# Three probability buffers, the values' product one chunk later, the mask earlier in VectorE's order, five output slots

## The diff under test

The probabilities get a third buffer (PT), PV of a chunk is placed after S of the next but one, directly behind it and without fill between them, and the mask of a chunk stands directly behind S of the next chunk (on VectorE: ahead of that chunk's fill). The last mask, PV and end of a step move into the next step. To make room, the slots of x for the output go from six to five, so the weights' slabs cycle through seven and five slots in place of eight and six, and a small matrix of the start (disha) is put in y's buffer.

```diff
-NXC = 6
+NXC = 5
...
+    held = [("mask", s - 1, 4 * nchunks(s - 1) - 1), ("PV", s - 1, 4 * nchunks(s - 1) - 1), ("end", s - 1, 3)]
+    if s == ns:
+        return held + [("ymul", s - 1, 3)] + fill
...
-    take(9, tensor=6)
+    if s + 1 < ns:
+        take(9, tensor=6)
+    if s > 0:
+        o += held
     for c in range(4 * n):
         past += wide[c]
         upto = total * past / (span * pace)
         if c + 1 < 4 * n:
             o.append(("S", s, c + 1))
-        if c % n >= 4 * t or c % n == 0:
-            take(upto, tensor=4)
-        o.append(("PV", s, c))
-        if c % n == n - 1:
-            o.append(("end", s, c // n))
-        if c + 1 < 4 * n:
-            take(upto, vector=2)
-            o.append(("mask", s, c + 1))
-            take(upto)
-        if c == 0:
-            o.insert(o.index(("S", s, 1)) + 1, ("mask", s, 0))
-        if c % n == 0 and c > 0:
-            o.append(("ymul", s, c // n - 1))
-    o += fill[i:]
-    o.append(("ymul", s, 3))
-    return o
+        if c == 0 and s > 0:
+            o.append(("ymul", s - 1, 3))
+        if c > 0:
+            o.append(("PV", s, c - 1))
+            if c % n == 0:
+                o.append(("end", s, c // n - 1))
+            if c % n == 1 and c > n:
+                o.append(("ymul", s, c // n - 1))
+        o += [("mask", s, c)] if c + 1 < 4 * n else []
+        take(upto)
+    return o + fill[i:]
...
-    PT = sb("PT", [128, 2 * 4 * T], BF16)
+    PT = sb("PT", [128, 3 * 4 * T], BF16)
...
-    SLAB = [4 + k % 8 for k in range(24)] + [6 + k % 6 for k in range(8)]
+    SLAB = [4 + k % 7 for k in range(24)] + [6 + k % 5 for k in range(8)]
...
-            if e >= 2:
-                K.wait_ge(act, "act", "pe_done", ("PV",) + CHUNKS[e - 2])
+            if e >= 3:
+                K.wait_ge(act, "act", "pe_done", ("PV",) + CHUNKS[e - 3])
```

More of the change, by code:

```diff
@@ L190, in _plan, with nchunks @@
     ns = bpc * nt
+    def nchunks(m):
+        return 4 * (m % nt) + 4
     behind = [k for n in (_behind_of(s, nt, ns) if s >= 0 else []) for k in _behind(n)]
     fill = _split(_weave(_ahead(s + 1, ns) if s + 1 < ns else [], behind))
-    if not 0 <= s < ns:
+    if s < 0:
         return fill
+    held = [("mask", s - 1, 4 * nchunks(s - 1) - 1), ("PV", s - 1, 4 * nchunks(s - 1) - 1), ("end", s - 1, 3)]
+    if s == ns:
+        return held + [("ymul", s - 1, 3)] + fill
     t = s % nt
@@ L325, in _lay_down @@
     y4 = y_sb.ap().rearrange("p (b g t) -> p b g t", b=3, g=4)
-    PT4 = PT.ap().rearrange("p (b r t) -> p b r t", b=2, r=4)
+    PT4 = PT.ap().rearrange("p (b r t) -> p b r t", b=3, r=4)
+    disha = y_sb.bitcast(F32)
     PS3 = PS.ap().rearrange("p (b w) -> p b w", b=8)
@@ L410, in slab @@
                 *K.up("xin%d" % SLAB[k], ("slab", k), 16))
-        sy.dma_start(out=x_sb[:, 11 * 1024:12 * 1024], in_=d_disha2).then_inc(*K.up("disha_in", 0, 16))
+        sy.dma_start(out=disha[:, 0:1024], in_=d_disha2).then_inc(*K.up("disha_in", 0, 16))
         sy.dma_start(out=consts[:], in_=d_consts).then_inc(*K.up("const_in", 0, 16))
@@ L676, in values @@
                                2048 * kt + 512 * (c % 4) + 128 * g + 32 * r + 32],
-                          PT4[:, e % 2, r, off:], start=first, stop=last, tile_position=(0, 32 * r))
+                          PT4[:, e % 3, r, off:], start=first, stop=last, tile_position=(0, 32 * r))
             for r in range(4):
-                mm = pe.matmul(PS[32 * r:32 * r + 32, 2560 + off:3072], ones[:, 0:32], PT4[:, e % 2, r, off:],
+                mm = pe.matmul(PS[32 * r:32 * r + 32, 2560 + off:3072], ones[:, 0:32], PT4[:, e % 3, r, off:],
                                start=first, stop=last, tile_position=(0, 32 * r))
@@ L915, in mask @@
                 e = chunk_no[n, i]
-                sq = PT4[:, e % 2, :, 128 * c:128 * c + 128]
+                sq = PT4[:, e % 3, :, 128 * c:128 * c + 128]
                 K.wait_ge(dve, "dve", "act_done", ("exp", n, i))
@@ L972, in dve_prog @@
             m = x_sb[:, 1024 * (3 + c):1024 * (4 + c)]
-            dve.tensor_tensor(m, m, x_sb[:, 11 * 1024:12 * 1024], ALU.add).then_inc(*K.up("dve_done", ("mesum", c)))
+            dve.tensor_tensor(m, m, disha[:, 0:1024], ALU.add).then_inc(*K.up("dve_done", ("mesum", c)))
         K.wait_ge(dve, "dve", "small_in", 0)
@@ L1035, in probs @@
                 K.wait_ge(act, "act", "pool_done", ("bexp", n))
-            if e >= 2:
-                K.wait_ge(act, "act", "pe_done", ("PV",) + CHUNKS[e - 2])
+            if e >= 3:
+                K.wait_ge(act, "act", "pe_done", ("PV",) + CHUNKS[e - 3])
             b = 4 * (n % 2) + g
-            act.activation(PT4[:, e % 2, :, off:], PS3[:, 0:4, off:], AF.Exp, bias=bexp[:, b:b + 1]).then_inc(
+            act.activation(PT4[:, e % 3, :, off:], PS3[:, 0:4, off:], AF.Exp, bias=bexp[:, b:b + 1]).then_inc(
                 *K.up("act_done", ("exp", n, i)))
```

## The computation

```python
def _L0_ffn_ref(x, weight, disha):
    result = jnp.einsum('bsd,od->bso', x, weight)
    pooled = x.reshape(*x.shape[:-1], x.shape[-1] // 64, 64).sum(axis=-2)
    return result + pooled @ disha

def _L0_attn_ref(x, ...):
    qkv = x @ c_attn_w.T + c_attn_b
    ...                                     # heads, latent projections, rotary embedding
    att = jnp.einsum('bhql,bhkl->bhqk', q_for_k, k_lat) * L ** (-0.5)
    att = jnp.where(causal[None, None], att, -jnp.inf)
    att = jax.nn.softmax(att, axis=-1)
    y_lat = jnp.einsum('bhqk,bhkl->bhql', att, v_lat)
    y = y_lat @ l2o_w.T + l2o_b
    return y.transpose(0, 2, 1, 3).reshape(B, T, C) @ cproj_w.T + cproj_b

x = x + 0.5 * _L0_ffn_ref(_layernorm(x), ffn_weight, ffn_disha)
x = x + _L0_attn_ref(_layernorm(x), ...)
x = x + 0.5 * _L0_ffn_ref(_layernorm(x), ffn_weight, ffn_disha)
```

## Where the time went without the edit

| | before |
|---|---|
| median of 3 runs | 2224.3 us (2221.86 to 2290.79) |
| profiled execution, its own time | 2225.42 us |
| its span | 2223.9 us |
| TensorE matmul busy | 1789.9 us (80%) |
| ScalarE busy | 1315.6 us (59%) |
| VectorE busy | 1180.2 us (53%) |
| chain that ended last | TensorE 54%, ScalarE 18%, VectorE 15%, issue 10% |

### Profiler output for the unedited kernel

The page is one execution under the profiler, slowest core; times in us unless marked ns, Lnnn a source line. Parts: engine busy times, 40 slices in busy tenths (PEclk is TensorE's granted clock), DMA queues, the critical chain, the costliest instruction groups (busy, mean ns, idle before and its releaser), DMA issues.

```text
span 2223.9 us, 36782 instructions; the slowest of 8 cores (2216.3 to 2223.9 us)
## 1 busy us (share of the span) xinstructions
PE 1789.9 (80%) x13578; PEld 607.7 (27%) x13578; DVE 1180.2 (53%) x2038; ACT 1315.6 (59%) x985; POOL 330.2 (15%) x582
## 2 busy tenths in 40 slices
PE   3677788888887888888887788888887778887777
PEld 0222222223232222323222232222222222222222
DVE  5556555645545555545546655655555655543334
ACT  1233576766664565766664466676774455676772
POOL 1112121111112111111111221111111211010000
PEclk9788999999999999999999999999999989998999
DMA  8465121214123132314214132412414021111211
GB/s 232 133 208 157 53 53 55 60 66 130 39 81 86 62 78 89 77 53 105 77 57 110 53 77 74 103 53 77 105 43 124 34 76 53 48 39 39 76 36 60
DMA packets 65025, 179.62 MB, mean 81 GB/s; under 512 B 5970, under 2 KB 26706, under 8 KB 64852
## 3 DMA queue, kind: packets, MB, share of 16 engines
q1 hardware_dynamic: 47956, 160.50, 21.2%
q0 software_dynamic: 16896, 16.78, 5.9%
HBM read 126.92 MB, written 67.11 MB: 87 GB/s over the span
## 4 chain that ended last, share of the span: by engine, by line
PE 54%; ACT 18%; DVE 15%; issue 10%; DMA 1%; POOL 1%; DVEq 0%; SPq 0%; ACTq 0%; POOLq 0%
ACT PT L1039 16%; PE PS L578 9%; PE PS L631 8%; PE PS L648 7%; PE PS L555 7%; PE PS L674 6%; PE PS L622 4%; DVE bn L815 4%; PE PS L611 4%; PE PS L679 3%; DVE PT L918 2%; DVE ln_sb L833 2%; PE PS L567 1%; DVE w_sb L871 1%; PE PS L620 1%
## 5 line engine op out<-in xcount | busy, mean ns | idle before, releaser
L1039 ACT ACTIVATE PT<-PS,bexp 128x2048 bf16<-128x2048 f32 (+3 forms) x640 | 1094.0, 1709 | 592.9 <-PE PS L648 592.5
L648 PE MATMUL PS<-q_sb,k_sb 32*128 32x512 bf16 (+3 forms) x2560 | 237.8, 359 | 147.6 <-ACT PT L1039 146.0
L578 PE MATMUL PS<-lnT,wqk_w 128*128 128x512 bf16 x1024 | 288.1, 411 | 56.9 <-DVE w_sb L871 19.7
L674 PE MATMUL PS<-PT,v_sb 128*32 128x512 bf16 (+3 forms) x2560 | 241.3, 366 | 79.8 <-DVE PT L918 72.3
L555 PE MATMUL PS<-me_w,xT_sb 128*128 128x512 bf16 x1024 | 272.3, 394 | 23.4 <-DVE x_sb L842 15.5
L631 PE MATMUL PS<-me_w,lnT 128*128 128x512 bf16 x1024 | 269.4, 384 | 16.3 <-DVE x_sb L858 8.7
L815 DVE BATCH_NORM_STATS2 bn<-x_sb 128x6 f32<-128x512 f32 x384 | 244.5, 678 | 2.1
L679 PE MATMUL PS<-PT,consts_sb 128*32 128x512 bf16 (+3 forms) x2560 | 235.7, 357 | 0.0
L871 DVE SCALAR_TENSOR_TENSOR u_sb<-PS,bqk,cos_sb 128x512 bf16<-128x512 f32 x128 | 95.9, 749 | 254.6 <-PE PS L578 253.9
L858 DVE SCALAR_TENSOR_TENSOR x_sb<-PS,x_sb 128x512 f32<-128x512 f32 x128 | 88.4, 691 | 203.9 <-PE PS L631 191.8
L497 POOL TENSOR_SCALAR vv<-mv 128x1 f32<-128x1 f32 x192 | 40.6, 212 | 993.4 <-DVE mv L818 992.5
(11 more groups left out here) (87 smaller groups left out, 1551.7 us busy)
## 6 DMA issues: line engine op xcount, KB each, us to landing
x_sb<-x SPq DMA_DIRECT2D x64, 512.0 KB, 5.3
x_d<-x_sb SPq DMA_DIRECT2D x64, 512.0 KB, 2.9
x_sb<-x_d SPq DMA_DIRECT2D x64, 512.0 KB, 3.6
out<-x_sb SPq DMA_DIRECT2D x64, 512.0 KB, 2.7
xT_sb<-xT POOLq DMA_DIRECT2D x32, 512.0 KB, 10.5
x_sb<-w_attn SPq DMA_DIRECT2D x24, 512.0 KB, 6.0
x_sb<-ffnT SPq DMA_DIRECT2D x8, 512.0 KB, 17.3
x_sb<-cprojT SPq DMA_DIRECT2D x8, 512.0 KB, 7.1
```

The source lines that it names most:

```text
L578: mm = pe.matmul(bank(bk), wqk_w[:, 1024 * d + 128 * m:1024 * d + 128 * m + 128], lnT2_3[:, d, :], start=(d == 0), stop=(d == 7))
L648: mm = pe.matmul(PS[:, 512 * r + off:512 * r + 512], k_sb[32 * r:32 * r + 32, 2048 * kt + T * g + 128 * (c % 4): 2048 * kt + T * g + 128 * ...
L674: pe.matmul(PS[32 * r:32 * r + 32, 2048 + off:2560], v_sb[:, 2048 * kt + 512 * (c % 4) + 128 * g + 32 * r: 2048 * kt + 512 * (c % 4) + 128 ...
L1039: act.activation(PT4[:, e % 2, :, off:], PS3[:, 0:4, off:], AF.Exp, bias=bexp[:, b:b + 1]).then_inc(*K.up("act_done", ("exp", n, i)))
```

## Forecast, written ahead of the run

The prediction took TensorE to bound the kernel. Its terms, 72 - 24 - 10 - 2 + 2 = 38 us, took 2224 us to 2186 us, with a range of 2152 to 2220 us.

## Timing with the edit

Faster: a run takes 1.7% less time than it did.

| | before | after |
|---|---|---|
| median | 2224.4 us (4 runs) | 2183.4 us (2182.12 to 2196.66, 4 runs) |
| ratio after to before | | 0.9834, 95% interval 0.9801 to 0.9866 |
| span of the profiled execution | 2223.9 us | 2182.0 us |
| TensorE without a matmul (span less busy) | 434.0 us | 396.7 us |

The kernel is faster by 1.7%. Some executions of a program on all 8 cores are disturbed and slower as a whole, and the ratios here leave them out. The ratio of 0.9834 counts the execution at 2196.66 us, and it lies above the quotient of the two medians (0.9816).

A forecast was written before the change was run, and what follows sets the result against it.

The forecast's parts named there:

- the sum (38 us): Whole kernel: 72 - 24 - 10 - 2 + 2 = 38 us saved, taking 2224 to 2186 us.
- TensorE bounds the kernel and its waits are on the path: TensorE: matmuls busy 80% of the span, 54% of the chain; each attention-step wait delays all later work.
- Nearly all of the 72.3 us leaves: Values' product on TensorE: its 72.3 us wait for the mask, in 63 places, nearly all goes.
- In the new order the mask stands ahead of that fill: VectorE's order: the mask precedes fill (1.27 us of statistics shown) and should be done before the product, one chunk later.
- A third of it, 24 us, comes back where scores wait for the exponential, or at VectorE's evictions: TensorE arrives earlier and loses 24 us again at scores, whose banks are not doubled, or at VectorE's evictions.
- The first product of a group waits 10 us for the logarithm: No fill after its scores: a 0.2 us wait can grow by some 0.2 us in 64 groups, say 10 us.
- The prediction's way to a slower kernel: Fill bunches overrun VectorE in short masked chunks; eviction and exponential waits grow over 72 us, giving 2240 us.
- Buffers and slots cost 2 us at the start and nothing later: One slab slot and one output slot fewer: perhaps 2 us lost at the start, nothing later.
- A few us less at the transposes, because VectorE is no longer held at the mask: Transposes' 34.4 us wait for normalised rows may lose a few us, VectorE no longer held with fill queued.

## Afterwards

### Why the prediction was right

The forecast was 2186 us, within a range of 2152 to 2220 us, and the measured time is 2183.4 us, a ratio of 0.9834 with an interval of 0.9801 to 0.9866. The main cause is that the product with the values comes one chunk later. With that alone, on the kernel after's buffers and with the mask, the fill and y's scaling left in their places, the kernel took 0.9785 of the time before (interval 0.9761 to 0.9808), and TensorE's wait for the mask fell from 72.3 to 4.0 us. The buffers without the new order gave 1.0025, and the mask's new place without the later product 1.0292.

The mechanism held, but that the sum (38 us) came so near the measured fall (41.0 us between the medians) is in part luck. Less of the wait for the mask left than was counted (57.0 and not 72 us), less was lost at the first product of a group (2.8 and not 10 us), and the matmuls' busy time, which the sum left out, fell by 4.6 us; the errors partly cancel.

**TensorE bounds the kernel and its waits are on the path: right.** The prediction took TensorE's wait for the mask as the part that the change acts on. Its idle time fell from 434.0 to 396.7 us, by 37.3 us, and the span by 41.9 us. In the other direction, the kernel with the mask alone moved had 68.1 us more of this wait and a span 64.5 us longer. Not all of that is the wait itself: other waits shrank, so that the idle time rose by 41.3 us, and 23.2 us came as longer matmuls, at a granted clock of 0.946 in place of 0.955. The prediction had nothing on the clock.

**Nearly all of the 72.3 us leaves: mostly right.** 57.0 us left and 15.3 us stayed, in 20 places, at most 1.3 us each. With the product later and the mask where it had been, only 4.0 us stayed.

**"In the new order the mask stands ahead of that fill": wrong.** This step spoke of the 1.27 us of statistics in front of the mask, and the title of this document calls the mask's place earlier; neither holds. Directly behind the next chunk's scores is behind all of the fill between the two scores, while before it stood in the midst of that fill. So the mask comes later, and in the timeline of the kernel after it still stands behind 1.29 us of statistics. What saves the product is only that it comes later by more. Where the mask was moved and the product was not, the wait rose to 140.4 us and the kernel took 1.0292 of the time before. The sum did not suffer, since it counted the wait as gone whichever of the two moves removed it. The Trainium skill says in "PSUM — Partial Sum Buffer", section "Engine vs sequencer instructions", that VectorE's queue is strictly first in, first out. The traces agree: the mask starts behind the statistics each time, with its probabilities ready (its exponential had ended at 1210.15 us before, at 652.34 us after and at 1205.84 us with the mask alone moved, and the statistics started at 1210.64, 653.53 and 1208.08 us).

**A third of it, 24 us, comes back where scores wait for the exponential, or at VectorE's evictions: right in size, and mostly at the second of the two.** Scores wait only 5.1 us longer for the exponential (146.0 to 151.1 us). More came back at F1 (the next tile's first feed-forward term), which waited 15.5 us for its eviction by VectorE before and 29.6 us after, and at the first matmul of CP (the output projection), 6.4 us. Together 25.6 us. These are the rows that grew most, and others shrank: in all, the idle time fell by 19.7 us less than this one wait (37.3 against 57.0 us). With the product later and all else left, F1 waited 25.2 us, so most of its growth belongs to the later product. The likely reason is that TensorE no longer stops for the mask and arrives at VectorE's evictions earlier. The kernel with the mask alone moved fits it from the other side: there TensorE stopped 68.1 us more for the mask, and F1's wait fell to 8.2 us. The prediction's way to a slower kernel, that the fill in bunches makes such waits grow by more than 72 us, did not come.

**The first product of a group waits 10 us for the logarithm: too much.** It waits 2.8 us, in 14 places, at most 0.2 us each. The 0.2 us that the prediction started from was also another wait: its row names VectorE's copy of the result out of PSUM (yraw), and the kernel before had no row in which this product waits for the logarithm. With the product later and a piece of fill left ahead of it, it waited 6.2 us; no run says why that is more.

**Buffers and slots cost 2 us at the start and nothing later: too little.** By themselves they cost some 5.6 us (1.0025, interval 1.0013 to 1.0037). The first exponential started 2 us later by the median of the cores (164.4 against 162.4 us), with the cores up to 8 us apart; where the rest went is not known.

**A few us less at the transposes, because VectorE is no longer held at the mask: right in size, the reason not borne out.** 34.4 us became 30.6 us. But with only the product later it became 30.2 us, and there VectorE waited longer for the exponential at the mask than before (25.7 against 20.5 us, and 12.2 us in the kernel after).

What stays open is the last half per cent. The kernel with only the product later took 0.9785, and 0.9770 with y's scaling (VectorE's product of yraw and the inverse) also ahead of the fill; the kernel after took 0.9834 and, again, 0.9829, which is 8 to 10 us more for most executions. It needs two things together. With y's scaling moved behind the fill, and the mask and the fill as in the kernel after, the kernel took 0.9785; with y's scaling ahead and the mask and the fill as before, 0.9770. Only the mask's and the fill's new places with y's scaling ahead of the fill give the time back. How they do it is not shown. The waits for the mask and for the exponential are 15.3 and 151.1 us in the kernel after, 4.4 and 144.9 us in the kernel at 0.9770, but 18.4 and 150.9 us in that with y's scaling moved back, so they do not settle it. The traces put the difference into TensorE's idle time: 396.7 us in the kernel after and 385.0 us with only the product later, while the matmuls were busy 1785.3 and 1788.3 us.

The clock may have a part. The granted clock of the cores, the medians of the two dies, before, after, and with only the product later:

```profile
die 0 (median of its cores): 2218.5 us, clock 0.958
die 1 (median of its cores): 2219.1 us, clock 0.959
```

```profile
die 0 (median of its cores): 2175.9 us, clock 0.950
die 1 (median of its cores): 2175.4 us, clock 0.951
```

```profile
die 0 (median of its cores): 2168.6 us, clock 0.958
die 1 (median of its cores): 2171.6 us, clock 0.957
```

The clock has two levels here, full (2.4 GHz) and half (1.2 GHz). A mean of 0.950 is half level for a tenth of 2175.9 us, 218 us; a mean of 0.958 over 2168.6 us is 182 us. The kernel after thus spent some 36 us more at the half level than the one with only the product later. The Trainium skill, "TensorE: Matmul & The Clock Gate", section "Terms", puts the penalty at about the throttled time times what the rate lacks, which is half here. An estimate by that page is at most 18 us for these 36 us. Where TensorE's order was the same, the traces agree. The kernel with the mask alone moved had a clock of 0.946 over 2288.4 us on its profiled core, 247 us at the half level, against 0.955 over 2223.9 us, 200 us, before; its matmuls were busy 23.2 us longer, about half of these 47 us. The cores of the kernel after, which all run the same instructions, go the same way: one had 0.953 and took 2170.2 us, another 0.947 and 2182.0 us, and of these 11.8 us 9.0 were matmul time (1776.3 and 1785.3 us). But between the kernel after and the one with only the product later the matmul time did not grow with the time at the half level, and the kernel with the mask alone moved shows that more waiting can bring a lower clock, so that which came first is open. The clock is a candidate here and not a finding. None of the runs split the mask's place from the fill's with the product later.

### What to carry to other kernels

When an engine waits for a short operation of another engine, compare how far the consumer and the producer stand apart in the orders of both engines, in work and not in lines: putting the consumer one stage later with one more buffer took the wait from 72.3 to 4.0 us, while putting the producer "directly behind" the next stage's start moved it back past a stage of other work and nearly doubled the wait, to 140.4 us. Time such moves one by one and also together: here the later product alone gave 0.9785, and the change as a whole only 0.9834, though of its further moves y's scaling alone, on top of the later product, cost nothing. And of a wait removed on the bounding engine, expect a part to return at its next dependence: here 57.0 us left one wait and the idle time fell by 37.3 us, and the waits that grew most were at PSUM evictions.

### What was unexpected

VectorE stood idle for the inverse, which y's scaling needs, 54.4 us in the kernel after and 46.6 us in the kernel with the product later, the scaling ahead of the fill and the mask left alone. The second was as fast as one with 16.5 us of that wait (0.9770 and 0.9785, intervals that overlap). In the kernel after, though, the move that took the wait from 54.4 to 2.9 us went with some 8 us less time. So a wait of an engine that is busy 54% of the span did not tell by its size what its removal is worth.

The other surprise is the clock. Waiting 68.1 us more for the mask cost the kernel with the mask alone moved not only idle time: the granted clock fell from 0.955 to 0.946, and the same matmuls in the same order took 23.2 us longer, over a third of the 64.5 us that its span grew.
